# Attention output projection: three runs of eight matmuls at every second step, in place of six runs of four

## The chip, the cores and the metric

The kernel runs on one core of a Trainium2 chip. A time is the device time of one execution in microseconds (us). The kernel before was timed three times; its median is 2526.51 us.

## What is computed

The reference is a gated cross-attention block followed by a gated mixture layer, for 32 batches of 128 rows of 1024 values:

```python
x = x + tanh(g_xattn) * xattn(layernorm(x), ctx, ctx)     # 16 heads x 4 superpositions, dk = 16
x = x + tanh(g_ffn)   * ffn(layernorm(x))                 # router over 64 experts, top 8
# xattn: q, k, v projections, mixing of the 4 superpositions, softmax(q k / sqrt(dk)) v per head, out @ Wo.T + bo
# ffn:   softmax(router) -> top 8 weights w; flat * sum(w) + w_dense @ expert_bias
```

## The kernel before, in words

Four stages follow each other: constants, the projections of k and v, the projection of q, the preparation of the output weights, and then the stage that this change touches, `attention_output_stage`. There the 32 batches run as a software pipeline that is written out by hand. A batch has 16 **units** (eight heads, half of a 128-column chunk), and the program is a sequence of **steps**; at each step every engine issues what is due at it. `due(i, u, at)` gives the batch whose part with the time `at` falls on step `u`, so that a part with `at` = 43 belongs to step 43 mod 16 = 11 and works on the batch that began two batches earlier. Steps are numbered 0 to 15 below; one turn of 16 steps moves the pipeline by one batch. The table `AT` sets the times, and everything behind the output projection hangs on `AT["x1"]`, the time of the residual:

```python
    AT["y"] = AT["turn_att"][-1] + 2
    AT["x1"] = (AT["y"] + Y_STEPS, AT["y"] + Y_PERIOD + Y_STEPS)
    AT["var"] = AT["x1"][1] + 1
    ...
    AT["mix"] = (AT["copy_w"] + 1, AT["copy_w"] + 3)
    AT["final"] = (AT["copy_w"] + 2, AT["copy_w"] + 4)
```

TensorE (PE) works at every step through, in this order: the scores of the step's unit (`score`, L823, two matmuls), at steps 0, 4, 8 and 12 two transposes (`turn_att`, L878), the shifted scores of the unit nine steps back (`shift`, L847, four matmuls), the output projection where it is due (`project`, L891), the weighted sum of the unit ten steps back (`weigh`, L858, eight small matmuls), then either one transpose of maxima (`turn_m`, L835, steps 1, 5, 9, 13) or four transposes (`turn_out`, L871, steps 2, 6, 10, 14), and last the small runs of the tail: `turn_n` (L904), `route` (L912, sixteen small matmuls in the trace), `turn_l` (L918), `turn_w` (L922) and `mix` (L930, two matmuls of 512 columns for each half h).

`project` makes 24 matmuls of 512 columns for each half of a batch's output row, 48 a batch. Before, `Y_STEPS = 6`: a run of four at six steps of eight, for the first half at steps 14, 15, 0, 1, 2, 3, for the second at 6 to 11.

VectorE (DVE) works strictly in the order of its own list at each step: the maximum of the scores (`maximum`, L1104), the low part of the attention rows at steps 0, 4, 8, 12 (`take_att`, L1127), the residual (L1134), the statistics (L1141), the variance (L1145, L1148), the norm, the router (L1168 to L1189), `scale_n` (L1196), `final` (L1203: the sum of `at_pZ` and `at_xn`), `split_m` (L1110) and `normalise` (L1117, L1120). The score tile `at_pS` has two buffers, so the scores of step k wait for the maximum of step k-2. The tile `at_pZ` has one buffer: the second half of `mix` waits until the first half's `final` has read it:

```python
            def mix(b, h):
                if h == 0:
                    pe.wait_ge(w_copied, b + 1)
                else:
                    pe.wait_ge(final_done, b * 2 + 1)
```

SyncE (SP) issues the loads in one queue. `load_quarter` brings a quarter of the next batch's q and k (nine DMAs, L762 and L767, the last of them of k_lo); it waits for the shifted scores of the quarter's last unit, at steps 12, 0, 4 and 8, and the scores of steps 0, 4, 8 and 12, four steps later, wait for it. Behind it stands `place_maxima` (L776).

Of the kernel before, what the change touches and what calls it, by code (L numbers as in the profile page):

```python
# [36 lines left out]
def wait(engine, semaphore, value):  # L37

    if not (isinstance(value, int) and value <= 0):
        engine.wait_ge(semaphore, value)  # L40
# [546 lines left out]
def attention_output_stage(nc, k, q_hi, q_lo, k_hi, k_lo, v, x, out):  # L587
# [22 lines left out]
    halves = D // BANK  # L610
    CH = BANK // P
    TERMS = 3 * KC
    Y_STEPS = 6
    ROUND = 2
    STEPS = ROUND * UB
    FILLS = 4
    Y_PERIOD = UB // halves
    CHAIN = 9

    AT = {"fill_v": tuple(1 + 2 * n for n in range(FILLS))}  # L620
# [2 lines left out]
    AT["turn_out"] = tuple(at + 1 for at in AT["copy_out"])  # L623
    AT["turn_att"] = tuple(at + 2 for at in AT["turn_out"])
    AT["y"] = AT["turn_att"][-1] + 2
    AT["x1"] = (AT["y"] + Y_STEPS, AT["y"] + Y_PERIOD + Y_STEPS)
    AT["bias_x"] = tuple(at - 2 for at in AT["x1"])
    AT["stats"] = (AT["x1"][0] + 1, AT["x1"][1])
    AT["var"] = AT["x1"][1] + 1
# [18 lines left out]
    with ExitStack() as ctx:  # L648
# [69 lines left out]
        def due(i, u, at):  # L718

            if (u - at) % UB:  # L720
                return None
            ahead = (u - at) // UB
            b = i * ROUND + ahead
            if isinstance(b, int) and not 0 <= b < B:
                return None
            return b, ahead % 2

        def unit_due(i, u, lag):


            U = i * STEPS + u - lag
            if isinstance(U, int) and not 0 <= U < B * UB:
                return None
            ahead = (u - lag) // UB
            return U, (u - lag) % UB, i * ROUND + ahead, ahead % 2
# [79 lines left out]
        def _(pe):  # L815
            def score(U, u, b, s):
                n, c, half = u // UQ, u // 2 % QC, u % 2
                if u % UQ == 0:
                    pe.wait_ge(qk_in[n], (b + 1) * (16 * LOADS))
                wait(pe, maxed, U - 1)  # L820
                for j in range(UH // 2):
                    q = half * (UH // 2) + j
                    last = nc.tensor.matmul(pS[u % 2][:, 2 * j:2 * j + 2, :], qp[n][0:SR, q, c, :], kbd[n][0:SR, :, q, c, :],  # L823
                                            start=True, stop=True)
                last.then_inc(scored, 1)

            def turn_m(b, n):

                pe.wait_ge(maxed, b * UB + (n + 1) * UQ)
                wait(pe, att_lo, b * NQ + n - 2)  # L830
                if isinstance(b, int) and b == 0:
                    wait(pe, m_lo, n)
                if isinstance(b, int) and b == 0 and n < 2:
                    pe.wait_ge(zeroed, NQ + 2 + n + 1)
                nc.tensor.transpose(pR[:, 0, :], nmax[n % 2][:, :], k.ident[:, :]).then_inc(m_turned, 1)  # L835

            def shift(U, u, b, s):

                n, c, half = u // UQ, u // 2 % QC, u % 2
                if u % UQ == 0:  # L840
                    pe.wait_ge(m_in[n], (b + 1) * (16 * MOVES))
                    if isinstance(b, int) and b == 0:
                        pe.wait_ge(ones_set, 2 * (n + 1))
                wait(pe, exped, U - 1)
                for h in range(UH):
                    q, a = half * (UH // 2) + h // 2, h % 2
                    last = nc.tensor.matmul(pT[u % 2][:, h, :], kbd[n][:, a, q, c, :], qp[n][:, q, c, :],  # L847
                                            start=True, stop=True)
                last.then_inc(shifted, 1)

            def weigh(U, u, b, s):
                pe.wait_ge(exped, U + 1)
                if u == 0:
                    pe.wait_ge(v_filled, (b + 1) * FILLS)
                if u % UQ == 0:
                    wait(pe, out_copied, b * NQ + u // UQ)
                for h in range(UH):
                    last = nc.tensor.matmul(pO[h * VW:(h + 1) * VW, u % UQ, :], va[s][:, u * UH + h, :],  # L858
                                            probT[u % RING][:, h, :], start=True, stop=True)
                last.then_inc(summed, 1)  # L860

            def turn_out(b, n):

                pe.wait_ge(out_copied, b * NQ + n + 1)
                later = b * NQ + n + 3
                if isinstance(later, int) and later > B * NQ:
                    pe.wait_ge(att_lo, later - 3)
                else:
                    pe.wait_ge(m_lo, later)
                for g in range(UQ):  # L870
                    last = nc.tensor.transpose(pR[:, g, :], outT[n % 2][:, g, :], k.ident[:, :])  # L871
                last.then_inc(out_turned, 1)

            def turn_att(b, n):

                pe.wait_ge(normed, b * NQ + n + 1)
                for c in range(QC):
                    last = nc.tensor.transpose(pR[:, c, :],  # L878
                                               attq[n % 2][:, c * HE:(c + 1) * HE, :].rearrange("p e d -> p (e d)"),
                                               k.ident[:, :])  # L880
                last.then_inc(att_turned, 1)

            def project(b, s, h, part):

                if part == 0:
                    if h == 0:
                        pe.wait_ge(att_lo, (b + 1) * NQ)
                    wait(pe, x1_done, b * 2 + h)
                for n in range(part * TERMS // Y_STEPS, (part + 1) * TERMS // Y_STEPS):
                    (a, c), kc = PASSES[n // KC], n % KC  # L890
                    last = nc.tensor.matmul(pY[:, :], att[s][a][:, kc, :], k.wo_parts[c][:, kc, h * BANK:(h + 1) * BANK],  # L891
                                            start=(n == 0), stop=(n == TERMS - 1))
                if part == Y_STEPS - 1:
                    last.then_inc(projected, 1)

            def turn_n(b, s, h):
                pe.wait_ge(n_done, b + 1)
                if h == 0:
                    wait(pe, final_done, b * 2)
                else:  # L900
                    pe.wait_ge(n_copied, b * 2 + 1)
                for c in range(CH):
                    kc = CH * h + c
                    last = nc.tensor.transpose(pZ[:, c * P:(c + 1) * P], xn[s][:, kc * P:(kc + 1) * P], k.ident[:, :])  # L904
                last.then_inc(n_turned, 1)

            def route(b):

                pe.wait_ge(n_copied, (b + 1) * 2)
                for kc in range(KC):  # L910
                    part = kc % 2 * E
                    last = nc.tensor.matmul(pZ[part:part + E, 0:P], k.routerT[:, kc, :], xnT[:, kc, :],  # L912
                                            start=(kc < 2), stop=(kc >= KC - 2))
                last.then_inc(lt_done, 1)
# [19 lines left out]
            def step(i, u):  # L934
                if d := unit_due(i, u, 0):
                    score(*d)
                for n in range(NQ):
                    if d := due(i, u, AT["turn_att"][n]):
                        turn_att(d[0], n)
                if d := unit_due(i, u, T_LAG):  # L940
                    shift(*d)
                for h in range(halves):
                    for part in range(Y_STEPS):
                        if d := due(i, u, AT["y"] + h * Y_PERIOD + part):
                            project(*d, h, part)
                if d := unit_due(i, u, PV_LAG):
                    weigh(*d)
                for n in range(NQ):
                    if d := due(i, u, AT["turn_m"][n]):
                        turn_m(d[0], n)  # L950
                    if d := due(i, u, AT["turn_out"][n]):
                        turn_out(d[0], n)
                for h in range(halves):
                    if d := due(i, u, AT["turn_n"][h]):
                        turn_n(*d, h)
                if d := due(i, u, AT["route"]):
                    route(d[0])
                if d := due(i, u, AT["turn_l"]):
                    turn_l(d[0])
                if d := due(i, u, AT["turn_w"]):  # L960
                    turn_w(d[0])
                for h in range(halves):
                    if d := due(i, u, AT["mix"][h]):
                        mix(d[0], h)

            rounds(pe, step)

        @block.scalar
# [336 lines left out]
```

## Time and profile before

| | us |
|---|---|
| three timed runs: median (lowest to highest) | 2526.51 (2524.42 to 2526.79) |
| the profiled execution: its own time | 2530.28 |
| its span, from the first to the last instruction | 2528.5 |
| PE busy, share of the span | 2404.0, 95% |
| DVE busy, share of the span | 1152.0, 46% |
| ACT busy, share of the span | 717.6, 28% |

The span is 1.8 us shorter than the execution's own time. A busy PE is one with a matmul in flight; matmuls overlap, so the spacing of their starts, not their duration, tells what a run costs. Views of the trace that are used below: the windows view (busy time of each engine in a stretch, the granted clock as a share of full speed), the waits view (who waited for whom, in total, times and longest), the timeline (instructions of one engine in order of time, neighbours of one line merged with their count), and the list of DMA issues with the median time to landing.

### The profile page before, as it was taken

The numbers are of one execution on the slowest core, as the hardware profiler recorded it, in microseconds if no ns is written. First come the engines' busy times: TensorE is split into PE (matmuls) and PEld (weight loads), VectorE is DVE, ScalarE is ACT, GpSimd is POOL, SyncE is SP. The second block draws the span as 40 slices with busy tenths as digits, with TensorE's granted clock in tenths as the row PEclk, the third lists the DMA queues.
The fourth block names the chain that finished last, engine by engine and source line by source line (L and its number), as shares of the span: only waits on it lengthen the run. The fifth ranks groups of instructions, "written<-read, shape, count | busy, mean of one in ns | idle before, by whom it ended". The sixth has DMA issues, their size and how long they took to land. (4 is left out here: it accounts for less than half of the span.)

```text
span 2528.5 us, 49258 instructions
## 1 busy us (share of the span) xinstructions
PE 2404.0 (95%) x17708; PEld 1962.9 (78%) x17708; DVE 1152.0 (46%) x2461; ACT 717.6 (28%) x1476; POOL 173.9 (7%) x274
## 2 busy tenths in 40 slices
PE   5999999999999699999759999999999999999997
PEld 4899998998998588888647777777777777777775
DVE  4221121121121444354164666666666666666664
ACT  3111110110110212112023444444444444444442
POOL 0000000000000000000010101110110111011101
PEclk9999999999999799999957999999999999999998
DMA  4222222222221423433353545554555455455541
GB/s 134 100 85 92 91 83 91 91 100 75 108 84 67 133 108 126 143 136 121 125 143 104 121 134 123 130 139 123 138 127 133 121 137 130 131 129 130 139 111 51
DMA packets 196802, 289.93 MB, mean 115 GB/s; under 512 B 32560, under 2 KB 134960, under 8 KB 196720
## 3 DMA queue, kind: packets, MB, share of 16 engines
q1 hardware_dynamic: 196192, 287.45, 39.2%
q10 hardware_dynamic: 528, 1.34, 0.2%
q8 instruction: 56, 0.92, 0.2%
q14 instruction: 26, 0.21, 0.0%
HBM read 185.92 MB, written 100.66 MB: 113 GB/s over the span
## 5 line engine op out<-in xcount | busy, mean ns | idle before, releaser
L1104 DVE TENSOR_REDUCE at_nmax<-at_pS 128x4 f32<-128x512 f32 x512 | 350.3, 685 | 226.2 <-PE at_pS L823 226.2
L974 ACT ACTIVATE at_probT<-at_pT 128x512 f32<-128x512 f32 x512 | 305.4, 597 | 283.7 <-PE at_pT L847 274.9
L847 PE MATMUL at_pT<-at_qp,at_kbd 100*128 100x128 f32 x2048 | 306.7, 274 | 2.2 <-DMA at_qp<-at_mT_lo 2.2
L847 PEld LDWEIGHTS at_pT<-at_qp,at_kbd 100*128 100x128 f32 x2048 | 281.1, 197 | 3.2 <-DMA at_qp<-at_mT_lo 2.8
L823 PE MATMUL at_pS<-at_kbd,at_qp 96*128 96x256 f32 x1024 | 254.7, 332 | 22.3 <-DMA at_kbd<-k_lo 18.6
L281 ACT ACTIVATE kv_st_hi<-kv_pO,kv_bias_t 128x256 fp32r<-128x256 f32 x128 | 60.6, 474 | 630.5 <-PE kv_pO L445 630.5
L823 PEld LDWEIGHTS at_pS<-at_kbd,at_qp 96*128 96x128 f32 x1024 | 171.7, 204 | 69.8 <-issue 37.1
L858 PE MATMUL at_pO<-at_probT,at_va 128*32 128x128 f32 x4096 | 222.9, 290 | 0.0
L355 DVE SCALAR_TENSOR_TENSOR kv_st_lo<-kv_pO,kv_bias_t,kv_st_hi 128x256 fp32r<-128x256 f32 x128 | 61.9, 484 | 297.3 <-ACT kv_st_hi L281 297.3
L858 PEld LDWEIGHTS at_pO<-at_probT,at_va 128*32 128x32 f32 x4096 | 81.5, 109 | 146.0 <-ACT at_probT L974 103.4
L373 DVE TENSOR_TENSOR kv_st_n<-kv_pO,kv_bias_n 128x512 f32<-128x512 f32 x64 | 44.3, 692 | 299.5 <-PE kv_pO L455 299.5
L891 PE MATMUL at_pY<-wo_hi,at_att_hi 128*128 128x512 f32 x512 | 147.5, 410 | 1.2 <-DVE at_xr L1134 1.2
L445 PE MATMUL kv_pO<-kv_actT_hi,kv_w_hi 128*128 128x256 f32 x1024 | 146.0, 285 | 1.5 <-DVE kv_actT_lo L348 1.5
L891 PE MATMUL at_pY<-wo_hi,at_att_lo 128*128 128x512 f32 x512 | 146.6, 408 | 0.0
L891 PE MATMUL at_pY<-wo_lo,at_att_hi 128*128 128x512 f32 x512 | 146.0, 407 | 0.0
L445 PE MATMUL kv_pO<-kv_actT_hi,kv_w_lo 128*128 128x256 f32 x1024 | 143.7, 283 | 0.0
L445 PE MATMUL kv_pO<-kv_actT_lo,kv_w_hi 128*128 128x256 f32 x1024 | 143.6, 283 | 0.0
L445 PEld LDWEIGHTS kv_pO<-kv_actT_hi,kv_w_hi 128*128 128x128 f32 x1024 | 132.5, 191 | 2.9 <-DVE kv_actT_lo L348 1.7
L445 PE MATMUL q_pO<-q_actT_hi,q_w_hi 128*128 128x512 f32 x512 | 130.9, 398 | 1.4 <-DVE q_actT_lo L348 1.4
L445 PEld LDWEIGHTS kv_pO<-kv_actT_hi,kv_w_lo 128*128 128x128 f32 x1024 | 132.1, 192 | 0.0
L445 PEld LDWEIGHTS kv_pO<-kv_actT_lo,kv_w_hi 128*128 128x128 f32 x1024 | 131.9, 191 | 0.0
L281 ACT ACTIVATE q_st_hi<-q_pO,q_bias_t 128x512 fp32r<-128x512 f32 x64 | 44.1, 689 | 305.4 <-PE q_pO L445 305.4
(135 smaller groups left out, 3552.0 us busy)
## 6 DMA issues: line engine op xcount, KB each, us to landing
at_qp<-q_hi SPq DMA_DIRECT2D x256, 128.0 KB, 3.0
at_kbd<-k_hi SPq DMA_DIRECT2D x512, 64.0 KB, 3.0
kv_x<-in_ctx_dram SPq DMA_DIRECT2D x32, 512.0 KB, 4.5
k_hi<-kv_st_hi SPq DMA_DIRECT2D x32, 512.0 KB, 2.8
k_lo<-kv_st_lo SPq DMA_DIRECT2D x32, 512.0 KB, 3.7
v_rows<-kv_st_n SPq DMA_DIRECT2D x32, 512.0 KB, 2.7
q_x<-in_x_dram SPq DMA_DIRECT2D x32, 512.0 KB, 8.1
q_hi<-q_st_hi SPq DMA_DIRECT2D x16, 1024.0 KB, 4.4
```

Of the source, the lines that this page charges most:

```text
L281: nc.scalar.activation(st_hi[h][:, :, c % CH, :].bitcast(F32R), pO[c % OB][:, 0:group].rearrange("p (b t) -> p b t", t=P), ACT.Identity, b ...
L355: nc.vector.scalar_tensor_tensor(out=st_lo[h][:, :, c % CH, :].bitcast(F32R), in0=pO[c % OB][:, 0:group].rearrange("p (b t) -> p b t", t=P ...
L373: nc.vector.tensor_tensor(st_n[t][:, h * BANK:(h + 1) * BANK], pO[j % OB][:, :], bias_n[:, h * BANK:(h + 1) * BANK], ALU.add).then_inc(res ...
L445: last = nc.tensor.matmul(pO[c % OB][:, 0:group], w_parts[0][a][:, kc, c * P:(c + 1) * P], actT[s][b][:, kc, :], start=(n == 0 and kc == 0 ...
L823: last = nc.tensor.matmul(pS[u % 2][:, 2 * j:2 * j + 2, :], qp[n][0:SR, q, c, :], kbd[n][0:SR, :, q, c, :], start=True, stop=True)
L847: last = nc.tensor.matmul(pT[u % 2][:, h, :], kbd[n][:, a, q, c, :], qp[n][:, q, c, :], start=True, stop=True)
L858: last = nc.tensor.matmul(pO[h * VW:(h + 1) * VW, u % UQ, :], va[s][:, u * UH + h, :], probT[u % RING][:, h, :], start=True, stop=True)
L891: last = nc.tensor.matmul(pY[:, :], att[s][a][:, kc, :], k.wo_parts[c][:, kc, h * BANK:(h + 1) * BANK], start=(n == 0), stop=(n == TERMS - 1))
L974: nc.scalar.activation(probT[u % RING][:, :, :], pT[u % 2][:, :, :], ACT.Exp).then_inc(exped, 1)
L1104: nc.vector.tensor_reduce(by_head[:, half * 2:half * 2 + 2, :, c], pS[u % 2][:, :, :].rearrange("p (j a) k -> p j a k", a=2), AX.X, ALU.ma ...
```

## The change

A run of the projection has eight matmuls instead of four and comes at every second step: for the first half at steps 14, 0 and 2, for the second at 6, 8 and 10. The residual's time follows the last run, so `AT["x1"]` moves from steps 4 and 12 to 3 and 11, and with it the whole tail (`var` to `final`) moves one step ahead: `mix` from steps 12 and 14 to 11 and 13, the first `final` from 13 to 12, `route` from 4 to 3. The second statistics stay in the step of the second residual, now 11; the first stay one behind theirs, now 4. Lines from 614 on have numbers one higher in the changed kernel.

```diff
-    Y_STEPS = 6
+    Y_STEPS = 3
+    Y_STRIDE = 2
...
-    AT["x1"] = (AT["y"] + Y_STEPS, AT["y"] + Y_PERIOD + Y_STEPS)
+    AT["x1"] = tuple(AT["y"] + h * Y_PERIOD + (Y_STEPS - 1) * Y_STRIDE + 1 for h in range(halves))
...
                 for h in range(halves):
                     for part in range(Y_STEPS):
-                        if d := due(i, u, AT["y"] + h * Y_PERIOD + part):
+                        if d := due(i, u, AT["y"] + h * Y_PERIOD + part * Y_STRIDE):
                             project(*d, h, part)
```

How the order of the instructions changes is shown at three places. The first is PE from step 13 on, in a full turn. Before:

```order
L823 MATMUL at_pS<-at_kbd,at_qp 128x256 x2
L847 MATMUL at_pT<-at_qp,at_kbd 128x128 x4
L858 MATMUL at_pO<-at_probT,at_va 32x128 x4
L835 MATMUL at_pR<-ident,at_nmax 128x128
L823 MATMUL at_pS<-at_kbd,at_qp 128x256 x2
L847 MATMUL at_pT<-at_qp,at_kbd 128x128 x4
L891 MATMUL at_pY<-wo_hi,at_att_hi 128x512 x4
L858 MATMUL at_pO<-at_probT,at_va 32x128 x4
L871 MATMUL at_pR<-ident,at_outT 128x128 x4
L930 MATMUL at_pZ<-e_hi,at_wT 128x512
L930 MATMUL at_pZ<-e_lo,at_wT 128x512
```

The same place, steps 13 and 14, in the changed kernel:

```order
L824 MATMUL at_pS<-at_kbd,at_qp 128x256 x2
L848 MATMUL at_pT<-at_qp,at_kbd 128x128 x4
L859 MATMUL at_pO<-at_probT,at_va 32x128 x4
L836 MATMUL at_pR<-ident,at_nmax 128x128
L931 MATMUL at_pZ<-e_hi,at_wT 128x512
L931 MATMUL at_pZ<-e_lo,at_wT 128x512
L824 MATMUL at_pS<-at_kbd,at_qp 128x256 x2
L848 MATMUL at_pT<-at_qp,at_kbd 128x128 x4
L892 MATMUL at_pY<-wo_hi,at_att_hi 128x512 x8
```

The second half of `mix` stood behind the projection run of step 14; it now stands ahead of it, directly behind the transpose of step 13.

The second place is DVE, steps 11 to 13. Before:

```order
L1104 TENSOR_REDUCE at_nmax<-at_pS 128x2x2 x2
L1127 TENSOR_TENSOR at_att_lo<-at_pR,at_att_hi 128x256
L1134 SCALAR_TENSOR_TENSOR at_xr<-at_pY,gates,at_xr 128x512
L1141 BN_STATS at_stats<-at_xr 128x6
L1104 TENSOR_REDUCE at_nmax<-at_pS 128x2x2
L1145 BN_AGGR at_mean_var<-at_stats 128x2
L1148 TENSOR_SCALAR at_var_rstd<-at_mean_var 128x1
L1203 TENSOR_TENSOR at_xn<-at_pZ,at_xn 128x512
```

And in the changed kernel:

```order
L1105 TENSOR_REDUCE at_nmax<-at_pS 128x2x2
L1135 SCALAR_TENSOR_TENSOR at_xr<-at_pY,gates,at_xr 128x512
L1142 BN_STATS at_stats<-at_xr 128x6
L1105 TENSOR_REDUCE at_nmax<-at_pS 128x2x2
L1128 TENSOR_TENSOR at_att_lo<-at_pR,at_att_hi 128x256
L1146 BN_AGGR at_mean_var<-at_stats 128x2
L1149 TENSOR_SCALAR at_var_rstd<-at_mean_var 128x1
L1204 TENSOR_TENSOR at_xn<-at_pZ,at_xn 128x512
```

The residual and the statistics moved ahead of a maximum and of `take_att`; the first `final` (the last row) stands one step earlier, behind the same work.

The third place is PE around `route`, the line with eight matmuls. Before it was the end of step 4:

```order
L823 MATMUL at_pS<-at_kbd,at_qp 128x256 x2
L878 MATMUL at_pR<-ident,at_attq 128x128 x2
L847 MATMUL at_pT<-at_qp,at_kbd 128x128 x4
L858 MATMUL at_pO<-at_probT,at_va 32x128 x4
L912 MATMUL at_pZ<-at_xnT,routerT 64x128 x8
L823 MATMUL at_pS<-at_kbd,at_qp 128x256 x2
```

Now it is the end of step 3:

```order
L859 MATMUL at_pO<-at_probT,at_va 32x128 x4
L913 MATMUL at_pZ<-at_xnT,routerT 64x128 x8
L824 MATMUL at_pS<-at_kbd,at_qp 128x256 x2
L879 MATMUL at_pR<-ident,at_attq 128x128 x2
L848 MATMUL at_pT<-at_qp,at_kbd 128x128 x4
```

The shifted scores of step 4 (L847), which release a load on SP's queue, stood ahead of `route` and now stand behind it.

## Rows read from the trace of the kernel before

**Rows 1.** Windows view, one turn of 16 steps: busy by engine, granted clock, DMA share.
```profile
1546.00:1582.50 36.50, 35.97 (x329) 26.76 (x328) 23.29 (x56) 15.14 (x34) 3.99 (x7) 1.00 0.54 124
```

**Rows 2.** Waits view, PE, 1260 to 2450 us: total, times, longest.
```profile
PE at_pS L823 <- DMA at_kbd<-k_lo: 18.6, 13, 12.1
```

**Rows 3.** Timeline of PE, steps 12 to 14: start, length, instruction, count.
```profile
1799.49 0.51 PE L823 MATMUL at_pS<-at_kbd,at_qp 96*128 96x256 f32 x2
...
1799.97 0.64 PE L847 MATMUL at_pT<-at_qp,at_kbd 100*128 100x128 f32 x4
1800.54 0.43 PE L858 MATMUL at_pO<-at_probT,at_va 128*32 128x128 f32 x8
1800.90 0.50 PE L930 MATMUL at_pZ<-e_hi,at_wT 128*128 128x512 f32 x1
...
1801.47 0.40 PE L823 MATMUL at_pS<-at_kbd,at_qp 96*128 96x256 f32 x2
1801.71 0.56 PE L847 MATMUL at_pT<-at_qp,at_kbd 100*128 100x128 f32 x4
1802.20 0.43 PE L858 MATMUL at_pO<-at_probT,at_va 128*32 128x128 f32 x8
1802.56 0.33 PE L835 MATMUL at_pR<-ident,at_nmax 128*128 128x128 f32 x1
1802.64 0.48 PE L823 MATMUL at_pS<-at_kbd,at_qp 96*128 96x256 f32 x2
1802.96 0.56 PE L847 MATMUL at_pT<-at_qp,at_kbd 100*128 100x128 f32 x4
1803.36 1.15 PE L891 MATMUL at_pY<-wo_hi,at_att_hi 128*128 128x512 f32 x4
1804.43 0.42 PE L858 MATMUL at_pO<-at_probT,at_va 128*32 128x128 f32 x8
1804.79 0.66 PE L871 MATMUL at_pR<-ident,at_outT 128*128 128x128 f32 x4
1805.20 0.48 PE L930 MATMUL at_pZ<-e_hi,at_wT 128*128 128x512 f32 x1
```

**Rows 4.** Timeline of PE from 1804.15 us: the last two matmuls of that projection run.
```profile
1803.88 0.63 PE L891 MATMUL at_pY<-wo_hi,at_att_hi 128*128 128x512 f32 x2
```

**Rows 5.** Timeline of PE in the q projection: a run of eight 512-column matmuls.
```profile
1060.36 1.98 PE L445 MATMUL q_pO<-q_actT_lo,q_w_hi 128*128 128x512 f32 x8
```

**Rows 6.** Timeline of DVE, steps 12 to 14.
```profile
1800.67 0.42 DVE L1127 TENSOR_TENSOR at_att_lo<-at_pR,at_att_hi 128x256 fp32r<-128x256 f32 x1
1801.01 0.74 DVE L1134 SCALAR_TENSOR_TENSOR at_xr<-at_pY,gates,at_xr 128x512 f32<-128x512 f32 x1
...
1802.40 0.68 DVE L1104 TENSOR_REDUCE at_nmax<-at_pS 128x4 f32<-128x512 f32 x1
1802.99 0.20 DVE L1145 BATCH_NORM_AGGREGATE at_mean_var<-at_stats 128x2 f32<-128x12 f32 x1
...
1803.30 0.69 DVE L1203 TENSOR_TENSOR at_xn<-at_pZ,at_xn 128x512 f32<-128x512 f32 x1
...
1805.48 0.26 DVE L1117 RECIPROCAL at_rden<-at_pR 128x16 f32<-128x16 f32 x1 [0.71 <-PE at_pR L871]
...
1806.20 0.69 DVE L1104 TENSOR_REDUCE at_nmax<-at_pS 128x4 f32<-128x512 f32 x1
```

**Rows 7.** Timeline of PE, steps 4 to 8: `route` and the scores of step 8.
```profile
1819.41 1.09 PE L912 MATMUL at_pZ<-at_xnT,routerT 128*64 128x128 f32 x16
...
1826.52 0.51 PE L823 MATMUL at_pS<-at_kbd,at_qp 96*128 96x256 f32 x2
```

**Rows 8.** Timeline of SP from 1823.1 us: the last DMA of step 8's load.
```profile
1823.05 0.37 SPq L767 DMA_DIRECT2D at_kbd<-k_lo  x1
```

**Rows 9.** DMA issues, 1500 to 2400 us: count, KB each, median us to landing.
```profile
at_kbd<-k_lo SPq DMA_DIRECT2D x196, 64.0 KB, 2.7
```

## The prediction, made before the changed kernel was run

> **What bounds the kernel now.** I read the windows view first. In one turn of 16 steps PE has a matmul in flight for 35.97 of 36.50 us, DVE works 23.29 us and ACT 15.14 us, and the granted clock is 1.00 [rows 1]. So a turn lasts as long as PE's list of runs, and the other engines count only where PE waits for them. The waits view names one such place: the scores waited 13 times for the last DMA of a load, 18.6 us together, of which the longest, 12.1 us, is the start of the stage; 6.5 us are left for the other 12 [rows 2]. Nowhere in a full turn does PE wait for DVE. Then I read the timeline, for two questions: what a projection run costs PE beyond its matmuls (starts of runs [rows 3]), and how much time DVE and the loads have in hand where the change takes steps out from between a producer and its reader [rows 3, 6 to 8]. All starts below are differences of two starts in these rows.
>
> **Term 1, fewer runs: a gain.** A run of four stands between the shifted scores (L847) and the weighted sum (L858). With it, that way takes 0.40 (1802.96 to 1803.36) plus 1.07 (1803.36 to 1804.43); without it, 0.49 (1801.71 to 1802.20) [rows 3]. A run of four thus costs 0.98 us. A run of eight costs 0.98 plus four more matmuls in the middle. Two rows bound the spacing of those. Eight matmuls of the same width last 1.98 us [rows 5] and the last two of a run of L891 last 0.63 us [rows 4]; taken as six spacings, the difference gives 0.225 each, and so a single one lasts 0.405. The whole run of four, (1.15 - 0.405)/3, gives 0.248 [rows 3], with its longer first spacing in it. I take the middle, 0.235, since the new matmuls lie inside a run of L891 but not at its start. Merging two runs into one then saves 0.98 - 0.94 = 0.04 us; the bounds are 0.08 saved and 0.01 lost. There are six merges a batch and 32 batches, 192 in all: **-8 us**, between -15 and +2.
>
> Here a rule would give more. The Trainium skill, TensorE: Matmul & The Clock Gate, section Back-to-back issue gap, puts the gap of a lone warm matmul at N/2.4 + 2.5 ns, an estimate of 0.216 us for 512 columns. By it a merge would save 0.98 - 0.86 = 0.12 us and the 192 merges 22 us. The rows show 0.225 at the least, so I keep 0.235 in the sum.
>
> **Term 2, `mix` behind the first `final`: a loss.** The second half of `mix` (L930) may start only when DVE's first `final` (L1203) has read `at_pZ`. Before, `final` ended at 1803.99 (1803.30 + 0.69 [rows 6]) and the second `mix` started at 1805.20 [rows 3]: 1.21 us in hand, and it had them because step 14 with its projection run, 1.79 us from 1802.64 to 1804.43, lay between. Now `mix` stands ahead of that step. I count both sides in the changed order from the start of the four transposes of step 10 (L871).
>
> PE: to the scores of step 11, 0.41 (as 1804.79 to 1805.20, what follows four transposes); scores to L847, 0.32 (1802.64 to 1802.96); L847 to L858, 0.49; L858 to the first `mix`, 0.36 (1800.54 to 1800.90); `mix` to the scores, 0.57 (1800.90 to 1801.47). That is 2.15 at step 12. There: to L847 with two transposes between, 0.48 (1799.49 to 1799.97), less 0.08 because scores behind `mix` get there sooner (0.24, 1801.47 to 1801.71, against 0.32); to L858 0.57; to the scores of step 13 0.36, and again 0.32, 0.49 and 0.36 to the transpose L835: 4.65. The step from L835 to `mix` is not in the trace; to the scores it is 0.08 (1802.56 to 1802.64), behind L858 it is 0.36. I take 0.10, since `mix` like the scores brings new weights behind a short transpose. PE wants the second `mix` at **4.75** [rows 3].
>
> DVE: from the same start to the reciprocal 0.69 (1804.79 to 1805.48), to the maximum of step 11 0.72 (to 1806.20), maximum to the next instruction 0.59 (1802.40 to 1802.99), residual and statistics to the next maximum 1.39 (1801.01 to 1802.40), maximum again 0.59, L1127 to its successor 0.34 (1800.67 to 1801.01), L1145 to `final` 0.31 (1802.99 to 1803.30), `final` itself 0.69: **5.32** [rows 6]. With 0.05 for the release, which no row here prices, PE waits 0.62 us. DVE stands ready at the reciprocal, because it was idle 0.71 us ahead of it [rows 6], and the maximum of step 12 is not held up: its scores are written by 2.6. Full turns in which a residual, a `mix` and scores all run: 29. **+18 us**; between 0, if the 0.36 holds and DVE's chain is a little shorter, and 0.9 x 29 = +26. Behind the waiting `mix` PE's whole list stands still, so this is lost in full; ACT and DVE catch up meanwhile and nobody gains by it.
>
> **Term 3, the load ahead of step 8: a loss.** Its last DMA is issued at 1823.05 [rows 8] and lands 2.7 us later by the median [rows 9], at 1825.75. The scores of step 8 start at 1826.52 [rows 7]: 0.77 us in hand. The load is released by L847 of step 4. Between that and step 8 stood `route`, 1.09 us long, of which about 1.0 is not hidden by the next run [rows 7]. It now stands ahead of step 4, outside the window. The eight projection matmuls inside the window remain, in one run, another 0.04 less. So 0.77 - 1.04 leaves the scores waiting 0.27 us; as landings scatter and early ones give nothing back, 0.3. In 29 turns: **+9 us**, between 0 and 0.64 x 29 = +18 (if the 2.7 count from the end of the issue, 0.37 later).
>
> **Term 4, the load ahead of step 4: a small gain.** `route` enters the window from step 0 to step 4 (1.0 us) and one run of four transposes, 0.4 us like that of L871, leaves it. With half a microsecond more in hand I take 4 of the 6.5 us of waits [rows 2] as gone: **-4 us**, between 0 and -6.5.
>
> **At nothing.** The loads ahead of steps 0 and 12: the window of the first takes in the wait of term 2, that of the second half of the twelve other moves; each gets no shorter. The tail's runs issue the same instructions; four of them now follow one transpose instead of four, and their order differs by a few hundredths in either direction. POOL's and SP's parts (bias, inverse deviation, store, load of x) keep their distance to what they feed. If one of these covers were gone, a tenth of a microsecond a turn is 3 us.
>
> **Sum.** -8 + 18 + 9 - 4 = +15 us on the profiled execution's 2530.28, which gives 2545.3. That execution lay 3.8 above the median of the runs, so I forecast **2541.5 us**, slower by 0.6%. The likeliest case's own range, from its terms' bounds, is 2533 to 2553.
>
> **Rivals.**
> - *Neither wait bites; only the merging is left* (faster). It decides at DVE's chain: if it takes 4.75 or less instead of 5.37, and the load lands 0.3 earlier than the median. For it: both differences are fractions of a microsecond, and 0.10 of the first is a choice. Against: seven pieces of the chain are read off the same engine doing the same work. -8 - 4: 2514.5.
> - *Only `mix` waits.* The load comes early enough. -8 + 18 - 4: 2532.5.
> - *Only the load is late.* -8 + 9 - 4: 2523.5.
> - *A long run hides its weight loads wholly.* Then its spacing is the 0.225 of the q projection [rows 5], the merges give the whole 15 us, and both waits stay: 2534.5. For it: that run has the same count and width. Against: the run of L891 as a whole shows 0.248. By the gap that the Trainium skill's section above states it would be an estimate of 2527.5.
> - *More waits.* Three steps in a row now have no projection run, and L835 of step 13 (wanted at 4.65) waits for L1127, which ends near 4.4 on DVE's count. Another 0.3 us a turn: 2550.
> - *The clock falls.* PE now idles in every turn; if the grant fell to 1.2 GHz in a tenth of the turns, 48 matmuls at twice 0.235 would cost 11 us more in each of three turns: about 2575. [Rows 1] show a turn with half a microsecond of idle at 1.00, that is 2.4 GHz. The Trainium skill, TensorE: Matmul & The Clock Gate, section A second HAM failure mode: psum-queue depth-cycling, speaks against this change: it describes frequent short gaps between groups of matmuls that make the clock swing. The trace shows such gaps without a fall.
> - That the change does not do what it says is excluded: the order shows the runs of eight.
>
> **How the numbers follow.** Both waits as forecast 0.55; neither 0.12; only `mix` 0.12; only the load 0.07; hidden loads 0.04; more waits 0.07; clock 0.03. A measurement here tells about 0.2%, 5 us, from no change. Faster by more: "neither" and a little of "only the load", 0.13. Within it: the rest of "only the load", half of "hidden loads" and the low edge of "only `mix`", 0.12. Slower: 0.75. The range leaves out "neither", "clock" and the upper half of "more waits", less than 0.2: 2524 to 2554.
>
> **What would show it.** Runs of eight that last 0.94 more than those of four (term 1). PE waiting for DVE's `final` at the second `mix` about 29 times, 0.6 us each (term 2), a wait that did not exist. At step 8 waits for the k_lo DMA in most turns, and fewer at step 4 (terms 3 and 4). A turn of 36.5 us that has become about 37. The prediction is wrong if the turn is shorter than before, if `mix` starts at once, or if PE's new idle stands elsewhere.

## The result and the profile after

The changed kernel takes 2541.98 us (median of four, 2539.57 to 2544.51) against 2526.65 for the kernel before: a ratio of 1.0061, 95% interval 1.0044 to 1.0079, so 15 us slower. The forecast was 2541.5. The profiled execution's span is 2540.1 us, 11.6 more than before.

One turn of 16 steps in the windows view, the columns as in [rows 1]:

```profile
1546.00:1583.00 37.00, 35.66 (x328) 27.74 (x325) 23.06 (x56) 15.13 (x34) 4.44 (x7) 1.00 0.46 125
```

The turn needs about half a microsecond more while PE is busy for less of it: 1.34 us idle in 37.00, against 0.53 in 36.50. The clock is still granted in full, at 2.4 GHz, and 1.00 is also the mean from 1365 to 2500 us. So PE does not work more slowly, it waits. The waits view of PE, 1260 to 2450 us, says for what:

```profile
PE at_pS L824 <- DMA at_kbd<-k_lo: 19.4, 19, 12.1
...
PE at_pZ L931 <- DVE at_xn L1204: 9.4, 28, 0.4
...
PE at_pR L836 <- DVE at_att_lo L1128: 0.2, 1, 0.2
```

The second row has no counterpart before: the second `mix` waited for DVE's first `final` 28 times. Waits for the k_lo DMA, 13 before [rows 2], are 19 now. The view counts only time in which no matmul is in flight; the tail of the matmul ahead covers part of each wait, so the starts in the timeline give the full price. PE at steps 10 to 14:

```profile
1797.48 0.66 PE L872 MATMUL at_pR<-ident,at_outT 128*128 128x128 f32 x4
...
1802.12 0.33 PE L836 MATMUL at_pR<-ident,at_nmax 128*128 128x128 f32 x1
1802.78 0.50 PE L931 MATMUL at_pZ<-e_hi,at_wT 128*128 128x512 f32 x1 [0.33 <-DVE at_xn L1204]
...
1803.59 0.56 PE L848 MATMUL at_pT<-at_qp,at_kbd 100*128 100x128 f32 x4
1803.99 2.09 PE L892 MATMUL at_pY<-wo_hi,at_att_hi 128*128 128x512 f32 x8
1806.01 0.43 PE L859 MATMUL at_pO<-at_probT,at_va 128*32 128x128 f32 x8
```

and DVE at the same place:

```profile
1798.17 0.26 DVE L1118 RECIPROCAL at_rden<-at_pR 128x16 f32<-128x16 f32 x1 [1.88 <-PE at_pR L872]
...
1799.41 0.74 DVE L1135 SCALAR_TENSOR_TENSOR at_xr<-at_pY,gates,at_xr 128x512 f32<-128x512 f32 x1
1800.18 0.69 DVE L1142 BATCH_NORM_STATS2 at_stats<-at_xr 128x6 f32<-128x512 f32 x1
1800.79 0.67 DVE L1105 TENSOR_REDUCE at_nmax<-at_pS 128x4 f32<-128x512 f32 x1
1801.38 0.41 DVE L1128 TENSOR_TENSOR at_att_lo<-at_pR,at_att_hi 128x256 fp32r<-128x256 f32 x1
...
1802.03 0.69 DVE L1204 TENSOR_TENSOR at_xn<-at_pZ,at_xn 128x512 f32<-128x512 f32 x1
```

From the reciprocal on DVE does not pause; it ends `final` at 1802.72, 5.24 us after the four transposes of step 10 started at 1797.48, and `mix` starts 0.06 later. PE had been at the transpose ahead of it 4.64 after the same start. And the scores of step 8, in PE's timeline:

```profile
1826.15 0.43 PE L859 MATMUL at_pO<-at_probT,at_va 128*32 128x128 f32 x8
1826.84 0.50 PE L824 MATMUL at_pS<-at_kbd,at_qp 96*128 96x256 f32 x2 [0.27 <-DMA at_kbd<-k_lo]
```

What follows L858 starts 0.36 later where nothing is waited for [rows 3]; here it takes 0.69, so 0.33 are the wait for the load.

### The profile page after: what moved, and what is told of

Same layout as the page of the kernel before. It is cut to its first block and busy times, and to the rows that moved or that the text cites. A ratio compares the mean times of both kernels' runs of the same rounds, so it can differ in the third digit from the quotient of the medians.

```text
span 2540.1 us, 49258 instructions
## 1 busy us (share of the span) xinstructions
PE 2406.1 (95%) x17708; PEld 1995.4 (79%) x17708; DVE 1144.4 (45%) x2461; ACT 698.2 (27%) x1476; POOL 172.5 (7%) x274
## 3 DMA queue, kind: packets, MB, share of 16 engines
q10 hardware_dynamic: 528, 1.34, 0.2%
## 5 line engine op out<-in xcount | busy, mean ns | idle before, releaser
L824 PEld LDWEIGHTS at_pS<-at_kbd,at_qp 96*128 96x128 f32 x1024 | 165.1, 198 | 72.9 <-issue 34.8
L1118 DVE RECIPROCAL at_rden<-at_pR 128x16 f32<-128x16 f32 x128 | 33.0, 258 | 237.0 <-PE at_pR L872 237.0
L892 PE MATMUL at_pY<-wo_hi,at_att_hi 128*128 128x512 f32 x512 | 135.7, 408 | 0.0
L892 PE MATMUL at_pY<-wo_hi,at_att_lo 128*128 128x512 f32 x512 | 133.3, 402 | 0.0
L892 PE MATMUL at_pY<-wo_lo,at_att_hi 128*128 128x512 f32 x512 | 133.2, 402 | 0.0
```

## The experiments

Every kernel was timed in five rounds beside the kernel before on the same chip; ratios are to that kernel, so they compare with 1.0061. The mean of a turn is taken over 25 turns, from the 21st to the 121st run of L878 (L879 in the changed kernels): 36.71 us before, 37.14 in the changed kernel. "Undisturbed" is a turn with no wait for a load: 36.49 before, which is the most frequent value, and 36.80 in the changed kernel, the lowest value, since most turns there have such a wait.

### Runs of eight, the tail at its old steps

```diff
-    AT["x1"] = tuple(AT["y"] + h * Y_PERIOD + (Y_STEPS - 1) * Y_STRIDE + 1 for h in range(halves))
+    AT["x1"] = tuple(AT["y"] + h * Y_PERIOD + (Y_STEPS - 1) * Y_STRIDE + 2 for h in range(halves))
```

> Runs of eight as in the changed kernel, but the residual and all that follows it stay at their old steps (residual 4 and 12, route 4, mix 12 and 14). Theory (the loss is the tail moved one step ahead of its cover; the runs of eight are a gain of 8 to 9 us): no wait of the second mix for DVE, waits of the scores of step 8 as rare as before, and 2526.65 - 9 = about 2518 us. Rival (the uneven steps, long runs beside three steps without one, are what costs): about 2535 to 2542 us, as in the changed kernel.

Measured: 2522.07 us against 2528.34, ratio 0.9977 (0.9967 to 0.9988), 6 us faster than before where 9 were expected. The waits for DVE at `mix` are gone and those for loads are what they were, 13:

```profile
PE at_pS L824 <- DMA at_kbd<-k_lo: 18.3, 13, 12.1
```

The undisturbed turn is 36.20, 0.29 less than before: 0.049 a merge, 9.4 us in 192 merges (a merge is two runs of four made into one). The rival, that the uneven steps themselves cost, falls: the same runs of eight gain when the tail keeps its place. The interval of the ratio goes from 3.0 to 8.3 us, so 9.4 lies just outside it, and the two profiled executions differ by 8.1. A microsecond or more of the merging's gain is thus missing from the time, and no run shows where.

### The first final earlier on DVE

```diff
-    AT["stats"] = (AT["x1"][0] + 1, AT["x1"][1])
+    AT["stats"] = (AT["x1"][0] + 1, AT["x1"][1] + 1)
...
                         take_att(*d, n)
+                for h in range(halves):
+                    if d := due(i, u, AT["final"][h]):
+                        final(*d, h)
...
-                for h in range(halves):
-                    if d := due(i, u, AT["final"][h]):
-                        final(*d, h)
```

> The changed kernel with one reordering on DVE: at each step the two final sums stand directly behind take_att, ahead of residual, statistics and variance, and the second statistics move from step 11 to 12. Theory: DVE's chain to the first final is about 1.1 us shorter (0.78 for the statistics, 0.31 for the variance), the second mix no longer waits (0.6 us in 29 turns, 17 us): 2542 - 17 = about 2525 us; the waits of step 8 for the load stay, about 8 us. Rival (mix would wait for something else at that place, or the time is lost elsewhere): no change, 2542 us.

Measured: 2526.43 us, ratio 0.9989 (0.998 to 0.9998); from 1.0061 that is 18 us gained. The `mix` rows are gone from the waits view; PE goes on behind the transpose of step 13 at once:

```profile
1800.46 0.33 PE L836 MATMUL at_pR<-ident,at_nmax 128*128 128x128 f32 x1
1800.55 0.48 PE L931 MATMUL at_pZ<-e_hi,at_wT 128*128 128x512 f32 x1
```

That step is 0.09, where the prediction had chosen 0.10. The undisturbed turn is 36.20 again, against 36.80 in the changed kernel: the wait of `mix` costs 0.60 a turn. The waits ahead of step 8 stay, 7.3 us in all, summed over the trace as what the scores start late behind the run ahead of them, from the sixth batch on (8.2 in the changed kernel, 0.3 before). The later sums of waits ahead of a step are taken in the same way.

### Route behind the shifted scores of step 4

```diff
                 if d := unit_due(i, u, T_LAG):
                     shift(*d)
+                if d := due(i, u, AT["route"] + 1):
+                    route(d[0])
...
-                if d := due(i, u, AT["route"]):
-                    route(d[0])
```

> The changed kernel with route moved from the end of step 3 to step 4, directly behind the shifted scores (the load's release) and ahead of the weighted sum. Theory: the window of the load ahead of step 8 gets its 1.0 us back, its waits (8 us in all) go, the window ahead of step 4 loses as much and gets some waits back (about 2 us): 2542 - 6 = about 2536 us. The wait of mix stays, about 17 us. Rival (the scores of step 8 wait because loads are slower between runs of eight, not because of route): no change, 2542 us.

Measured: 2539.11 us, ratio 1.0035 (1.0021 to 1.0048), 6.6 us gained on 1.0061. The waits for loads are nearly gone and that of `mix` stands:

```profile
PE at_pS L824 <- DMA at_kbd<-k_lo: 14.6, 4, 12.2
PE at_pZ L931 <- DVE at_xn L1204: 9.2, 27, 0.4
```

Ahead of step 8 they sum to 0.4 us, ahead of step 4 to 0.8, where the changed kernel has 0.7. So the place of `route` makes the late load of step 8, as the theory says. The rival falls by the load itself: from its first issue to its last landing it takes 6.27 us in the changed kernel, 6.29 before and 6.23 here (means over 22 turns), so it is not slower between runs of eight. The 2 us that were expected to come back at step 4 did not come. The interval of this ratio and that of the changed kernel just overlap; it is the trace that shows the waits gone.

### Both edits

The two diffs above together.

> Both edits together (final sums early on DVE, route behind the shifted scores of step 4). Theory: the two waits add, so 2542 - 17 - 6 = about 2519 us, close to the kernel with the old tail. Rival (one wait hides the other, so that removing one gives the whole or the sum falls short): 2525 us or more.

Measured: 2528.53 us, ratio 1.0006 (0.9995 to 1.0017). The expected 2519 is missed, and the kernel is no faster than with the first edit alone. Both waits are gone but for 0.7 us ahead of step 8, and the undisturbed turn is 36.20, but the mean is 36.79: the scores of step 4 now wait, 12.8 us in all.

```profile
1814.17 0.42 PE L859 MATMUL at_pO<-at_probT,at_va 128*32 128x128 f32 x8
1815.38 0.50 PE L824 MATMUL at_pS<-at_kbd,at_qp 96*128 96x256 f32 x2 [0.78 <-DMA at_kbd<-k_lo]
```

SP's timeline shows what stands ahead of that load on its queue:

```profile
1802.34 0.35 SPq L796 DMA_DIRECT2D at_vn<-v_rows  x1
...
1805.95 0.35 SPq L782 DMA_DIRECT2D at_xr<-in_x_dram  x1
1806.58 0.33 SPq L763 DMA_DIRECT2D at_qp<-q_hi  x1
```

Means over 22 turns, from the traces, of the load ahead of step 4, in us; the first column counts from the start of the releasing run to the first issue:

| kernel | release (L847 of step 0) to first issue | issue to last landing | issue to the scores |
|---|---|---|---|
| before | 1.03 | 8.32 | 8.79 |
| changed | 0.84 | 7.66 | 9.40 |
| final early | 1.15 | 8.28 | 9.11 |
| route late | 0.83 | 7.55 | 8.40 |
| both | 1.15 | 8.31 | 8.47 |

The waits of `mix` had been worth something to this load. They make the way from step 12 to step 0 longer, so that more of what stands on the queue ahead of the load for step 4 is done when that load is released. In the changed kernel x (512 KB) is issued 0.7 us ahead of the end of the releasing run, with both edits 0.1 us. v, also 512 KB, has landed by then in either, on the mean, and x lands 3.8 and 4.6 us behind it, so of the two it is x that is under way together with the load. Without the waits of `mix` the load is issued 0.3 us later behind its release and takes 0.6 to 0.8 us longer to land; `route` takes the microsecond that would have covered it. The two waits did not add because taking the first away uncovers a third.

### The load of v moved behind the load for step 4

```diff
-    AT = {"fill_v": tuple(1 + 2 * n for n in range(FILLS))}
+    AT = {"fill_v": tuple(5 + n for n in range(FILLS))}
...
-                    if attend and n == 0:
+                    if attend and n == 1:
```

First on the kernel with the old tail:

> The kernel with runs of eight and the old tail, with the load of v moved on SP's queue from behind the load for step 0 to behind the load for step 4, and the four fills of v on POOL from steps 1, 3, 5, 7 to 5, 6, 7, 8. Theory (the load for step 4 is late because v and x, 512 KB each, stand ahead of it on the queue): its issue comes 0.3 us sooner after the shifted scores of step 0, the waits of the scores of step 4 (2.9 us in all) fall to about 1 us, 2522 - 2 = about 2520 us. Rival (x alone, 512 KB issued directly ahead, sets the landing; or v now competes with the load's last part): waits as before or more, 2522 us or above.

Measured: 2516.66 us against 2528.06, ratio 0.9959 (0.9946 to 0.9972), the lowest ratio of all. The waits of step 4 fell from 2.9 us to 0.02, where about 1 was expected. The time fell by 5 us, which these waits alone do not explain; the interval overlaps that of the kernel with the old tail (0.9967 to 0.9988), and the profiled execution, 2524.42 us, was the slowest of the six, so its trace does not show where the rest came from.

Then on the kernel with both edits:

> The kernel with both edits (final sums early, route behind the shifted scores of step 4) with v moved on the queue in the same way. Theory: its waits at step 4 (12.8 us in all, 0.44 us a turn) come from a window of 8.47 us against a landing of 8.31; 0.3 us more takes most of them: about 4 us left, 2528.5 - 9 = about 2520 us. Rival as in the run before: 2528 us or above.

Measured: 2519.11 us, ratio 0.9963 (0.995 to 0.9976), not to be told apart from the run before. The waits of step 4 fell from 12.8 to 1.8 us:

```profile
PE at_pS L824 <- DMA at_kbd<-k_lo: 15.7, 8, 12.1
```

The issue comes 0.88 behind its release instead of 1.15, and the landing takes 7.79 instead of 8.31. This confirms the third wait: with v out of the way x is issued 0.8 us ahead of the end of the releasing run again. How much of the landing is due to the place on SP's queue, and how much to x moving at the same time, was not separated.

### Runs of twelve

```diff
-    Y_STEPS = 3
-    Y_STRIDE = 2
+    Y_STEPS = 2
+    Y_STRIDE = 4
...
-    AT["x1"] = tuple(AT["y"] + h * Y_PERIOD + (Y_STEPS - 1) * Y_STRIDE + 1 for h in range(halves))
+    AT["x1"] = tuple(AT["y"] + h * Y_PERIOD + (Y_STEPS - 1) * Y_STRIDE + 2 for h in range(halves))
```

> Runs of twelve at steps 14 and 2, 6 and 10 with the tail at its old steps (residual 4 and 12). Theory: two more merges a turn save 0.05 us each (3 us in all), but three steps without projection now stand ahead of the transposes of step 0 (turn_n), which wait for DVE's norm and second final of step 15: by the same count as for mix, DVE is done 3.44 us after the four transposes of step 14 and PE is there after 3.0, so 0.45 us in about 29 turns, 13 us; some waits for loads at steps 4 and 12, 0 to 6 us. About 2522 - 3 + 13 + 3 = 2535 us. Rival (longer runs are simply cheaper, and the chain on DVE does not decide): 2519 us.

Measured: 2522.51 us, ratio 0.9979 (0.9969 to 0.999): nearer to the rival, and no faster than runs of eight with the old tail (0.9977). The waits view has only 0.2 us of PE waiting there. DVE's second `final` and PE's transposes:

```profile
1802.35 0.68 DVE L1204 TENSOR_TENSOR at_xn<-at_pZ,at_xn 128x512 f32<-128x512 f32 x1
```

```profile
1802.72 0.42 PE L859 MATMUL at_pO<-at_probT,at_va 128*32 128x128 f32 x8
1803.09 0.44 PE L905 MATMUL at_pZ<-ident,at_xn 128*128 128x128 f32 x2
```

DVE ends at 1803.03; PE would have come 0.36 after 1802.72, at 1803.08. My count on PE's side left out the second `mix`, which with the old tail stands behind the four transposes of step 14 and adds about half a microsecond. With it PE is there after 3.5, not 3.0, and DVE's 3.44 with 0.06 for the release makes the same: a tie. The starts in the trace fit that. The transposes stand 0.37 to 0.59 us behind L858 in every full turn but the first, where with runs of eight and the old tail it is 0.36; this adds up to 2.3 us, and 13 were forecast. So the count was at fault, not the idea that the later of two chains decides. Turns without a wait for a load are mostly 36.10 and 36.15, 0.05 to 0.10 less than with runs of eight for two further merges; 0.10 was expected.

## Why the prediction was right, point by point

- **Term 1 (-8).** The run of eight shown lasts 2.09 us (2.08 by the median), the way from its start to L858 is 2.02 against 1.07 before, so four more matmuls cost 0.95 in these rows. The kernel with the old tail gives the finer number: 0.049 a merge, 9.4 us, which makes 0.233 for each of them. The chosen spacing of 0.235 was right within a hundredth; the 0.225 of the rival "a long run hides its weight loads wholly" would have given 0.08 a merge. The Trainium skill (TensorE: Matmul & The Clock Gate, Back-to-back issue gap) has a formula for a lone warm matmul, which by the same section counts too much for a stream of this width; the estimate of 0.216 us from it would have given 0.12 a merge. The trace does not agree for these runs: their matmuls are spaced wider, not closer.
- **Term 2 (+18).** The place, the cause and the count (28 waits for 29) are as forecast. DVE's chain was 5.24 for 5.32, PE's transpose at 4.64 for 4.65, and the step behind it 0.09 for 0.10. In this turn the wait is 0.57; over the turns 0.60 (36.80 against 36.20), 17 us in 29. Taking DVE's work out from ahead of `final` gave 18 us back, with PE's own order unchanged. The release, 0.05 by assumption, is 0.06 here. The lower bound of nothing was too easily given: with 0.36 for the step behind the transpose, the prediction's own chains still leave 0.36 us a turn, 10 us.
- **Term 3 (+9).** 8.2 us in all ahead of step 8, in 23 of 27 turns, 0.33 in the turn shown, for 0.3 forecast; less the 0.3 us before. Moving `route` back took them away. Two small errors cancel in it: before the change, the load of step 8 landed 2.54 us behind its last issue on the mean, not 2.7, which is the median over all steps; and the scores that wait for it start 0.12 behind the landing, which the prediction left out.
- **Term 4 (-4).** Ahead of step 4 the starts add up to 3.7 us of waits before and 0.7 after: -3.
- **The sum.** -9.4 + 17.4 + 7.9 - 3.0 = +12.9 from the rows after, for +15 forecast; the medians differ by 15.3 and the two spans by 11.6. The waits ahead of steps 0 and 12, which the prediction left at nothing, fell from 1.5 us to 0.1; with them the sum is 11.5, as the spans have it. The terms missed by a microsecond or so each, and the medians differ by 4 us more than the profiled executions: that the forecast lies within a microsecond of the median is luck. The likeliest case's range of 2533 to 2553 does not follow from the bounds of the terms either; added up, they reach from 2505 to 2573.
- **At nothing.** Right for the changed kernel but for that microsecond and a half, and incomplete as a statement on covers: the prediction said that the window of the load ahead of step 0 takes in the wait of term 2, and gave the load ahead of step 4 its half microsecond from `route` alone. That the wait of `mix` also lets more of what stands ahead of that load on the queue get done was not seen. It changes nothing in the sum of this change, and it is why the two repairs do not add.
- **Rivals.** "Only `mix`" and "only the load" are excluded by the two runs that take away one wait each, "neither" by both. "More waits": the transpose of maxima (L836 in the changed kernel) waited for L1128 once, 0.2 us, so it stands at the edge but does not count. The clock did not fall: 1.00 in a turn with 1.34 us of idle, and 1.00 in the mean of the stage's full turns. The Trainium skill (TensorE: Matmul & The Clock Gate, A second HAM failure mode: psum-queue depth-cycling) describes a kernel in which frequent short gaps between groups of matmuls make the clock swing; the gaps of this trace do not.

## What to carry to other kernels

In a pipeline written out by hand, a work item that is moved takes its cover from whoever had it: list for each moved run what now lies between each producer and its reader, on PE and on the queues, and count both chains from one common start. Where a table derives later times from the end of an item, a shorter item silently moves the whole tail; here the merging was worth 9 us, and the step by which the tail moved with it cost 25 and gave 3 back. And count every run on both sides, since one `mix` left out of a chain was enough to forecast a loss of 13 us where 2 came; and when a wait is removed, look for another that it had been covering.

## What was not expected of the hardware

The time from issue to landing of the same nine DMAs of a load was 7.5 to 8.3 us ahead of step 4 and 6.2 to 6.4 us ahead of steps 0 and 8 (means of each kernel), over all kernels with runs of four and of eight. Ahead of step 12, where a store of 512 KB stands ahead of the load on the queue, it was 6.55 to 7.35 us. So what was issued directly ahead of a load (x with 512 KB ahead of step 4) goes with up to two microseconds of its landing; that it is the cause was not tested by a run without x. A median over the whole stage, 2.7 us for the last DMA [rows 9], hides that.
